# The experts' squares on VectorE, from PSUM and SBUF, in place of GpSimd

## The chip, the cores and the metric

The kernel runs on one core of a Trainium2 chip. The metric is the time of one execution on the device, in microseconds (us); shown is the median of three runs of the kernel before. The engines are TensorE (PE in the rows, its weight loads PEld), VectorE (DVE), ScalarE (ACT), GpSimd (POOL) and SyncE (SP). Each takes its instructions in the order in which they are written, and waits on semaphores.

## What is computed

One decoder layer over 16 sequences (batches) of 256 tokens with 128 channels: a selective-scan block (convolution, step sizes, 16 states, read-out), then cross-attention with 8 heads over 1024 keys, then a mixture of experts, with a layer norm over the sum behind each. The part that the change touches is the mixture of experts. Cut to what matters:

```
h = jnp.einsum('td,edw->etw', xf, W1e)      # 8 experts, 128 -> 128, for every token
a = jnp.square(jax.nn.relu(h))
y = jnp.einsum('etw,ewd->etd', a, W2e)
out = jnp.einsum('etd,te->td', y, cw)       # cw: the two largest router weights, else 0
```

## The kernel before

It is written engine by engine, with semaphores by hand. All engines run the same pipeline over iterations i = -3 to 17; the middle ones are a hardware loop. In iteration i, batch i + 2 (jf) is in the front of the scan block, batch i + 1 (js) in the scan, batch i in the attention, batch i - 1 (jx) in the experts, and batch i - 2 (jo) is stored. An iteration has eight slots, h = 0 to 7, one for each attention head; the order of each engine's work within a slot is the order of the lines in its `iteration` function. Below, "slot 5" means h == 5.

In each slot TensorE makes the score products of a head (tiles `st`, L411 to L413), the weighted sums (`gb`, L421), the head's output (`qz`, L553) and, for the head two ahead, the products from which VectorE takes the row maxima (`sm`, L433). VectorE takes the two maxima of a slot (`mx`, L957, 128 x 1024 out of PSUM), makes the next head's low part (`q_lo`), two or so scans (`hst`, L931) and additions of states (`ysum`, L942), and adds each head's output (`acc`, L1072). GpSimd prepares the scans (`db`, L803) and multiplies their results (`hc`, L810). ScalarE does the exponentials.

The experts of batch jx come in four pairs, p = 0 to 3, one in each of slots 4 to 7. For a pair:

1. TensorE makes both experts' layers, 128 x 512, into the PSUM bank `fb` (`expert_hidden`, L450 to L452, six matmuls).
2. ScalarE writes the positive part to the SBUF tile `relu` (`hidden_relu`, L659) and signals `fb_drained`.
3. GpSimd multiplies `relu` by itself into `hid` (`square`, L884) and signals `hid_ready`. In slots 4, 5 and 7 this instruction stands behind one `db` and ahead of the `hc` of that slot.
4. TensorE multiplies `hid` by the second weights (`expert_outs`, L467, eight records in the trace), into `fb` again, or for the last batch into `gb`.
5. VectorE adds the result, weighted by the router (`acc2`, shown as `acc<-fb`, L1115, four instructions), and TensorE may write `fb` anew.

On TensorE, `expert_outs` stands late in its slot: behind the first `sm` products and the head's output `qz`, and in slot 7 ahead of the second `sm` products, in the other slots behind them. For the last batch nothing else is left: TensorE makes the layer of pair p + 1 ahead of the outputs of pair p, as soon as ScalarE has read the bank (`fb_drained`), so that GpSimd's square and VectorE's additions of neighbouring pairs can overlap.

Router weights are made on VectorE in slot 4 (`den_logit`, `prob`, `above`, `tied`, and so on).

Of the kernel before, what the change touches and what calls it, by code (L numbers as in the profile page):

```python
# [25 lines left out]
PAIRS = E // 2  # L26
# [37 lines left out]
def last(j):  # L64
    return isinstance(j, int) and j == B - 1
# [31 lines left out]
def decoder(nc, d, out):  # L97
    with ExitStack() as ctx:
# [209 lines left out]
        outs_full = sem("outs_full")  # L308
        fb_drained = sem("fb_drained")
        route = sem("route")  # L310
        hid_ready = sem("hid_ready")
        acc2_added = sem("acc2_added")
        out_stored = sem("out_stored")
# [65 lines left out]
        def _(pe):  # L379
# [57 lines left out]
            def expert_hidden(jx, p):  # L437

                if p == 0:
                    pe.wait_ge(fb_drained, 6 * jx + 2)  # L440
                    pe.wait_ge(x2_lo_ready, jx + 1)
                    if isinstance(jx, int) and jx == 0:
                        pe.wait_ge(w1_lo_set, 1)
                elif last(jx):
                    pe.wait_ge(fb_drained, 6 * jx + 2 + p)
                else:
                    pe.wait_ge(acc2_added, E * jx + 2 * p)
                for e in range(2):
                    ws, hidden = slice(W * (2 * p + e), W * (2 * p + e) + W), fb[:, L * e:L * e + L]
                    mm(hidden, w1_hi[:, ws], x2_hi[:, :], start=True, stop=False)  # L450
                    mm(hidden, w1_hi[:, ws], x2_lo[:, :], start=False, stop=False)
                    m = mm(hidden, w1_lo[:, ws], x2_hi[:, :], start=False, stop=True)  # L452
                m.then_inc(hidden_full, 1)

            def expert_outs(jx, p):

                pe.wait_ge(hid_ready, PAIRS * jx + p + 1)
                if not last(jx):
                    pe.wait_ge(fb_drained, 6 * jx + 3 + p)
                elif p:  # L460
                    pe.wait_ge(acc2_added, E * jx + 2 * p)
                else:
                    pe.wait_ge(g_t_ready, B * HEADS // 2)
                for e in range(2):
                    for qt in range(QT):
                        k = H * (QT * e + qt)
                        m = mm(outs_bank(jx)[:, k:k + H], hid[:, e, 128 * qt:128 * qt + 128], w2[:, 2 * p + e, :], start=True, stop=True)  # L467
                m.then_inc(outs_full, 1)
# [13 lines left out]
            def iteration(i):  # L482
                jn, jf, js, jx = i + 3, i + 2, i + 1, i - 1
                for h in range(HEADS):
# [70 lines left out]
                        m.then_inc(z_full, 1)  # L555

                    if valid(jx) and h == 3:
                        pe.wait_ge(fb_drained, 6 * jx + 1)
                        for qt in range(QT):
                            m = mm(fb[:, E * qt:E * qt + E], x2_t[:, 128 * qt:128 * qt + 128], router_w[:, :], start=True, stop=True)  # L560
                        m.then_inc(fb_full, 1)
# [42 lines left out]
        def _(act):  # L604
# [50 lines left out]
            def hidden_relu(jx, p):  # L655
                act.wait_ge(hidden_full, PAIRS * jx + p + 1)
                if due(past := PAIRS * jx + p):
                    act.wait_ge(hid_ready, past)
                fn(relu[:, :, :], fb[:, :].rearrange("p (e t) -> p e t", e=2), ACT.Relu).then_inc(fb_drained, 1)  # L659

            def iteration(i):
                jn, jf, js, jx, jo = i + 3, i + 2, i + 1, i - 1, i - 2
# [130 lines left out]
        def _(pool):  # L793
# [18 lines left out]
            def iteration(i):  # L812
                jf, js, jx = i + 2, i + 1, i - 1
                for h in range(HEADS):
                    jd = js if h < FIRST else js + 1
                    states = [n for n in SCANS[h] if n is not None] if valid(jd) else []
                    if valid(i) and h == 3:

                        pool.wait_ge(normed[0], QT * (i + 1))
                        if due(past := QT * i):  # L820
                            pool.wait_ge(normed[1], past)
                        tt(acc[:, :, :], x1[:, :, :], bout[:, :, :], ALU.add).then_inc(acc_started, 1)
                    if 0 in states:
                        if valid(jx):
                            square(jx, h - EXPERT_SLOT)
                        drive(jd, 0)
                    for k, n in enumerate(states):
                        if n + 1 < N:
                            drive(jd, n + 1)
                        if k == 0 and n and valid(jx) and EXPERT_SLOT <= h < EXPERT_SLOT + PAIRS:  # L830
                            square(jx, h - EXPERT_SLOT)
                        if k == 0 and valid(jf) and h == 2:
                            channels(jf)
                        if k == 1 and valid(jx) and h == 3:
                            low_x2(jx)
                        if n == 0:
                            start_sum(jd)
                        if not shared(jd, n):
                            read_out(jd, n)
                    if not states and valid(jf) and h == 2:  # L840
                        channels(jf)
                    if not states and valid(jx) and h == 3:
                        low_x2(jx)
                    if not states and valid(jx) and EXPERT_SLOT <= h < EXPERT_SLOT + PAIRS:
                        square(jx, h - EXPERT_SLOT)
                    if valid(jf) and h == 5:
                        pool.wait_ge(step_w_ready, jf + 1)
                        tt(step_w[:, :, :], step_e[:, :, :], step_w[:, :, :], ALU.subtract).then_inc(step_r_ready, 1)
                        pool.wait_ge(step_s_ready, jf + 1)
                        pool.wait_ge(step_r_ready, jf + 1)  # L850
                        if due(past := N * jf):
                            pool.wait_ge(da_ready, past)
                        tt(dt[:, :, :], step_s[:, :, :], step_w[:, :, :], ALU.add).then_inc(dt_ready, 1)  # L853
                        pool.wait_ge(dt_ready, jf + 1)
                        pool.wait_ge(u_ready, jf + 1)
                        tt(dtu[:, :, :], dt[:, :, :], u[:, :, :], ALU.mult).then_inc(dtu_ready, 1)
                    if valid(jf) and h == 7:
                        pool.wait_ge(gs_ready, jf + 1)
                        if due(past := jf):
                            pool.wait_ge(y_ready, past)  # L860
                        tt(gate[:, :, :], vz[:, CT:2 * CT, :], gs[:, :, :], ALU.mult).then_inc(gate_ready, 1)
# [12 lines left out]

            def low_x2(jx):
                pool.wait_ge(x2_hi_ready, jx + 1)
                pool.wait_ge(fb_drained, 6 * jx + 1)
                tt(x2_lo[:, :], x2_t[:, :], x2_hi[:, :].bitcast(F32), ALU.subtract).then_inc(x2_lo_ready, 1)

            def square(jx, p):  # L880
                pool.wait_ge(fb_drained, 6 * jx + 3 + p)
                if due(past := PAIRS * jx + p):
                    pool.wait_ge(outs_full, past)
                tt(hid[:, :, :], relu[:, :, :], relu[:, :, :], ALU.mult).then_inc(hid_ready, 1)  # L884

            def low_weights():
                pool.wait_ge(others_loaded, OTHERS)
# [6 lines left out]
        def _(dve):  # L894
# [72 lines left out]
            def centre(k, j):  # L967
                dve.wait_ge(rstd_ready[k], j + 1)
                if due(past := QT * j):
                    dve.wait_ge(normed[k], past)  # L970
                v.scalar_tensor_tensor(shift[k][:, :], mean_var[k][:, :, 0], -1.0, rstd[k][:, :], ALU.mult, ALU.mult) \
                    .then_inc(shift_ready[k], 1)

            def convolve(jf, taps):

                dve.wait_ge(mb_drained, front_base(jf) + 1)
# [12 lines left out]
            def iteration(i):  # L989
                jf, js, jx, jo = i + 2, i + 1, i - 1, i - 2  # L990
                for h in range(HEADS):
# [26 lines left out]
                        centre(1, jx)  # L1018
                    if valid(jx) and h == EXPERT_SLOT:

                        dve.wait_ge(fb_drained, 6 * jx + 2)
                        v.tensor_scalar(den_logit[:, :, :], ex_logit[:, :, :], 1.0, None, ALU.add).then_inc(route, 1)
                        dve.wait_ge(route, ROUTE * jx + 1)
                        v.reciprocal(prob[:, :, :], den_logit[:, :, :]).then_inc(route, 1)
                        dve.wait_ge(route, ROUTE * jx + 2)
                        other = prob[:, :, :].unsqueeze(2).to_broadcast([128, QT, E, E])
                        own = prob[:, :, :].unsqueeze(3).to_broadcast([128, QT, E, E])
                        v.tensor_tensor(above[:, :, :, :], other, own, ALU.is_gt).then_inc(route, 1)
                        v.tensor_tensor(tied[:, :, :, :], other, own, ALU.is_equal).then_inc(route, 1)
# [6 lines left out]
                        v.tensor_tensor(y[:, :, :], ysum[:, :, :], gate[:, :, :], ALU.mult).then_inc(y_ready, 1)  # L1036
                    if h < HEADS - 1:
                        scan_part(0)
                    if valid_head(g + 2):
                        row_max(g + 2, 1)  # L1040
                    if valid(js) and h == 6:
# [61 lines left out]
                    if valid(jx) and EXPERT_SLOT <= h < EXPERT_SLOT + PAIRS:  # L1103
# [6 lines left out]
                        for e in range(2):  # L1110
                            if p or e:
                                dve.wait_ge(acc2_added, E * jx + 2 * p + e)
                            for qt in range(QT):
                                k = H * (QT * e + qt)
                                m = v.scalar_tensor_tensor(acc2[:, qt, :], outs_bank(jx)[:, k:k + H], top_w[:, qt, 2 * p + e:2 * p + e + 1],  # L1115
                                                           (acc2 if p or e else x2)[:, qt, :], ALU.mult, ALU.add)
                            m.then_inc(acc2_added, 1)
                    if valid(jf) and h == 5:

                        dve.wait_ge(step_e_ready, jf + 1)  # L1120
# [70 lines left out]
```

## Time and profile before

| | us |
|---|---|
| median of three runs | 1680.51 (1680.25 to 1682.29) |
| the profiled execution | 1683.22 |
| its span in the trace | 1681.4 |
| VectorE busy | 1438.8 |
| TensorE (matmul) busy | 1380.1 |
| GpSimd busy | 1089.3 |
| ScalarE busy | 888.0 |

The span is the time from the first to the last instruction in the trace; the execution's own time is a little longer. Busy times are sums over the whole span, and engines run beside each other, so that what an instruction is worth is read from the place where it stands. The granted clock of TensorE is 0.928 of full speed over the span.

### The profile page before, as it was taken

The numbers are of one execution on the slowest core, as the hardware profiler recorded it, in microseconds if no ns is written. First come the engines' busy times: TensorE is split into PE (matmuls) and PEld (weight loads), VectorE is DVE, ScalarE is ACT, GpSimd is POOL, SyncE is SP. The second block draws the span as 40 slices with busy tenths as digits, with TensorE's granted clock in tenths as the row PEclk, the third lists the DMA queues.
The fourth block names the chain that finished last, engine by engine and source line by source line (L and its number), as shares of the span: only waits on it lengthen the run. The fifth ranks groups of instructions, "written<-read, shape, count | busy, mean of one in ns | idle before, by whom it ended". The sixth has DMA issues, their size and how long they took to land.

```text
span 1681.4 us, 22367 instructions
## 1 busy us (share of the span) xinstructions
PE 1380.1 (82%) x5696; PEld 886.5 (53%) x5696; DVE 1438.8 (86%) x2308; ACT 888.0 (53%) x1978; POOL 1089.3 (65%) x701
## 2 busy tenths in 40 slices
PE   3137988888898888889888888988888887988996
PEld 2024555555564555556455555546555564655664
DVE  4989799989899898989989898998989899888553
ACT  4334655556555455655545565555556555554442
POOL 3779576767667676776767676676767677665011
PEclk9558999999899999989999998999999999999997
DMA  6030203021110302121030202003020210300000
GB/s 218 4 104 14 94 4 104 4 76 35 74 35 3 107 3 76 34 76 31 3 107 3 77 33 76 31 3 107 3 86 24 76 31 2 107 4 1 4 1 7
DMA packets 33873, 79.07 MB, mean 47 GB/s; under 512 B 4864, under 2 KB 16448, under 8 KB 33824
## 3 DMA queue, kind: packets, MB, share of 16 engines
q1 hardware_dynamic: 33376, 78.29, 14.0%
q8 instruction: 21, 0.34, 0.1%
q10 hardware_dynamic: 448, 0.20, 0.0%
q14 instruction: 28, 0.23, 0.0%
HBM read 75.86 MB, written 2.62 MB: 47 GB/s over the span
## 4 chain that ended last, share of the span: by engine, by line
DVE 37%; PE 36%; issue 19%; ACT 4%; POOL 2%; DVEq 1%; DMA 1%; ACTq 0%; SPq 0%; POOLq 0%
DVE ysum L942 10%; PE gb L421 10%; DVE hst L931 8%; DVE mx L957 6%; PE sm L433 4%; PE st L411 3%; PE st L412 3%; PE st L413 3%; PE fb L467 2%; DVE acc L1072 2%; DVE acc L1115 2%; PE qz L553 2%; ACT x L652 1%; DVE y L1036 1%; DVE vz L986 1%
## 5 line engine op out<-in xcount | busy, mean ns | idle before, releaser
L810 POOL TENSOR_TENSOR hc<-hst,c_all 128x512 f32<-128x512 f32 x248 | 394.2, 1590 | 353.9 <-DVE hst L931 353.9
L421 PE MATMUL gb<-p_t,ctx 128*97 128x512 f32 x1024 | 547.9, 617 | 0.1
L803 POOL TENSOR_TENSOR db<-dtu,b_all 128x512 f32<-128x512 f32 x256 | 411.1, 1609 | 0.2
L931 DVE TENSOR_TENSOR_SCAN hst<-da,db 128x512 f32<-128x512 f32 x256 | 385.7, 1507 | 16.1 <-issue 11.8
L632 ACT ACTIVATE p_t<-st 128x512 f32<-128x512 f32 x512 | 302.1, 590 | 151.7 <-PE st L413 144.9
L957 DVE TENSOR_REDUCE mx<-sm 128x1 fp32r<-128x1024 f32 x256 | 311.3, 1216 | 73.7 <-PE sm L433 72.5
L411 PE MATMUL st<-q_hi,key_hi 97*128 97x512 f32 x512 | 315.0, 615 | 0.8 <-issue 0.7
L942 DVE TENSOR_TENSOR ysum<-ysum,hc 128x512 f32<-128x512 f32 x256 | 263.4, 1029 | 0.1
L640 ACT ACTIVATE da<-dt,a_neg 128x255 f32<-128x255 f32 x512 | 227.4, 498 | 35.7 <-POOL dt L853 34.5
L433 PE MATMUL sm<-key_hi,q_hi 96*128 96x512 f32 x512 | 179.4, 432 | 65.3 <-DVE mx L957 62.2
L412 PE MATMUL st<-q_lo,key_hi 97*128 97x512 f32 x512 | 208.6, 407 | 0.0
L413 PE MATMUL st<-q_hi,key_lo 97*128 97x512 f32 x512 | 206.8, 404 | 0.0
L421 PEld LDWEIGHTS gb<-p_t,ctx 128*97 128x97 f32 x1024 | 161.1, 170 | 42.0 <-issue 1.6
L761 ACT ACTIVATE q_hi<-sm 1x256 fp32r<-1x256 f32 x128 | 48.2, 376 | 249.1 <-PE sm L590 249.0
L433 PEld LDWEIGHTS sm<-key_hi,q_hi 96*128 96x128 f32 x512 | 87.6, 197 | 123.0 <-DVE mx L957 59.0
L411 PEld LDWEIGHTS st<-q_hi,key_hi 97*128 97x128 f32 x512 | 100.7, 197 | 92.5 <-issue 68.2
L884 POOL TENSOR_TENSOR hid<-relu 128x512 f32<-128x512 f32 x64 | 89.4, 1397 | 74.4 <-ACT relu L659 68.4
L412 PEld LDWEIGHTS st<-q_lo,key_hi 97*128 97x128 f32 x512 | 102.1, 199 | 48.4 <-issue 45.6
L413 PEld LDWEIGHTS st<-q_hi,key_lo 97*128 97x128 f32 x512 | 100.0, 195 | 23.0
L553 PEld LDWEIGHTS qz<-wvo,g_t 97*128 97x128 f32 x512 | 76.3, 191 | 59.6 <-issue 58.0
L1015 DVE TENSOR_TENSOR q_lo<-qz,q_hi 96x256 fp32r<-96x256 f32 x128 | 52.9, 413 | 57.3 <-ACT q_hi L683 56.5
L478 PE MATMUL qz<-x_hi,wqk_hi 128*96 128x256 f32 x128 | 75.8, 592 | 28.1 <-DVE acc L1072 26.8
(138 smaller groups left out, 1989.7 us busy)
## 6 DMA issues: line engine op xcount, KB each, us to landing
b_all<-bc_rows SPq DMA_DIRECT2D x64, 512.0 KB, 6.6
c_all<-bc_rows SPq DMA_DIRECT2D x64, 512.0 KB, 7.5
x_t<-in_x_t SPq DMA_DIRECT2D x16, 128.0 KB, 2.1
x_tok<-in_x SPq DMA_DIRECT2D x16, 128.0 KB, 2.1
out<-out_tok SPq DMA_DIRECT2D x16, 128.0 KB, 4.6
w<-in_w SPq DMA_DIRECT2D x2, 512.0 KB, 7.2
p_t<-in_wq_t SPq DMA_DIRECT2D x1, 512.0 KB, 6.0
p_t<-in_wo SPq DMA_DIRECT2D x1, 512.0 KB, 7.3
```

What stands on the lines that cost most here:

```text
L411: mm(st[c % 2][:, :], key_hi[:, ks], hi, start=True, stop=False)
L412: mm(st[c % 2][:, :], key_hi[:, ks], lo, start=False, stop=False)
L413: mm(st[c % 2][:, :], key_lo[:, ks], hi, start=False, stop=True).then_inc(st_full, 1)
L421: m = mm(gb[0:CD + 1, :], ctx_1[:, kt, :], p_t[:, kt, :, :].rearrange("p a q -> p (a q)"), start=kt == 0, stop=kt == KT - 1)
L433: m = mm(sm[:, 512 * k:512 * k + 512], q_hi[0:CD, (h // 2) % 2, h % 2, 128 * qt:128 * qt + 128], key_hi[0:CD, 512 * k:512 * k + 512], star ...
L632: fn(p_t[:, CH * (h % 2) + c, :, :], st[c % 2][:, :].rearrange("p (a q) -> p a q", a=2), ACT.Exp).then_inc(p_ready, 1)
L640: m = fn(da[:, n % RING, ct, 1:L], dt[:, ct, 1:L], ACT.Exp, scale=a_neg[:, ct, n:n + 1])
L803: tt(db[:, n % RING], dtu[:, :, :], b_all[:, n:n + 1, :].to_broadcast([128, CT, L]), ALU.mult).then_inc(db_ready, 1)
L810: tt(hc[:, n % RING], hst[:, n % RING], c_all[:, n:n + 1, :].to_broadcast([128, CT, L]), ALU.mult).then_inc(hc_ready, 1)
L931: v.tensor_tensor_scan(rows, decays, drives, 0.0, ALU.mult, ALU.add).then_inc(scan_done, 1)
L942: v.tensor_tensor(ysum[:, :, :], ysum[:, :, :], hc[:, n % RING], ALU.add).then_inc(ysum_done, 1)
L957: v.tensor_reduce(mx[:, qt, CD:CD + 1], sm[:, :], AX.X, ALU.max).then_inc(max_ready, 1)
```

## The change

GpSimd's `square` is gone. VectorE has a `square` of its own, which multiplies the layer in PSUM (`fb`) by its positive part in SBUF (`relu`), which is the square of the positive part. ScalarE's positive part signals a semaphore of its own, `relu_ready`, and `fb_drained` counts two a batch in place of six. `hid_ready` now says both that the square is there and that the bank has been read; so TensorE's outputs wait for it alone, and for the last batch the next pair's layer waits for it in place of `fb_drained`.

```diff
             def expert_hidden(jx, p):
...
                 elif last(jx):
-                    pe.wait_ge(fb_drained, 6 * jx + 2 + p)
+                    pe.wait_ge(hid_ready, PAIRS * jx + p)
...
             def expert_outs(jx, p):
                 pe.wait_ge(hid_ready, PAIRS * jx + p + 1)
-                if not last(jx):
-                    pe.wait_ge(fb_drained, 6 * jx + 3 + p)
-                elif p:
+                if last(jx) and p:
                     pe.wait_ge(acc2_added, E * jx + 2 * p)
...
-                fn(relu[:, :, :], fb[:, :].rearrange("p (e t) -> p e t", e=2), ACT.Relu).then_inc(fb_drained, 1)
+                fn(relu[:, :, :], fb[:, :].rearrange("p (e t) -> p e t", e=2), ACT.Relu).then_inc(relu_ready, 1)
...
-            def square(jx, p):
-                pool.wait_ge(fb_drained, 6 * jx + 3 + p)
-                if due(past := PAIRS * jx + p):
-                    pool.wait_ge(outs_full, past)
-                tt(hid[:, :, :], relu[:, :, :], relu[:, :, :], ALU.mult).then_inc(hid_ready, 1)
...
+            def square(jx, p):
+
+                dve.wait_ge(relu_ready, PAIRS * jx + p + 1)
+                if due(past := PAIRS * jx + p):
+                    dve.wait_ge(outs_full, past)
+                v.tensor_tensor(hid[:, :, :], fb[:, :].rearrange("p (e t) -> p e t", e=2), relu[:, :, :], ALU.mult).then_inc(hid_ready, 1)
...
                     if h < HEADS - 1:
                         scan_part(0)
+                    if valid(jx) and EXPERT_SLOT <= h < EXPERT_SLOT + PAIRS and (h == EXPERT_SLOT or not last(jx)):
+                        square(jx, h - EXPERT_SLOT)
                     if valid_head(g + 2):
                         row_max(g + 2, 1)
...
                             m.then_inc(acc2_added, 1)
+                        if last(jx) and p + 1 < PAIRS:
+                            square(jx, p + 1)
```

On VectorE the square stands between the two maxima of its slot. Slot 7 of the hardware loop, before: `q_lo` is the next head's low part, `mx` the maxima, `hst` a scan (REGISTER_ALU and ISA rows are the sequencer's own).

```order
L1012 SCALAR_TENSOR_TENSOR gs<-vz,gs 128x512 [waits gs_l_ready]
L1014 REGISTER_ALU
L1015 TENSOR_TENSOR q_lo<-qz,q_hi 96x256 [waits q_hi_ready]
L954 ISA
L957 TENSOR_REDUCE mx<-sm 128x1 [waits row_full,sm_full]
L954 REGISTER_ALU
L957 TENSOR_REDUCE mx<-sm 128x1 [waits row_full,sm_full]
L922 REGISTER_ALU
L931 SCALAR_TENSOR_TENSOR hst<-da,db 128x512 [waits hc_ready,db_ready,da_ready]
```

The same place on VectorE with the change:

```order
L1006 SCALAR_TENSOR_TENSOR gs<-vz,gs 128x512 [waits gs_l_ready]
L1008 REGISTER_ALU
L1009 TENSOR_TENSOR q_lo<-qz,q_hi 96x256 [waits q_hi_ready]
L941 ISA
L944 TENSOR_REDUCE mx<-sm 128x1 [waits row_full,sm_full]
L963 REGISTER_ALU
L966 TENSOR_TENSOR hid<-fb,relu 128x512 [waits outs_full,relu_ready]
L941 REGISTER_ALU
L944 TENSOR_REDUCE mx<-sm 128x1 [waits row_full,sm_full]
L909 REGISTER_ALU
L918 SCALAR_TENSOR_TENSOR hst<-da,db 128x512 [waits hc_ready,db_ready,da_ready]
```

The square has come in behind the slot's first maximum and ahead of its second; nothing else moved there.

For the last batch, VectorE's rows before are additions alone (`acc<-gb` is the weighted output of a pair), here the second half of pair 0, pair 1 and the first half of pair 2:

```order
L1115 SCALAR_TENSOR_TENSOR acc<-gb,top_w,acc 128x128 [waits acc2_added]
L1115 SCALAR_TENSOR_TENSOR acc<-gb,top_w,acc 128x128
L1115 SCALAR_TENSOR_TENSOR acc<-gb,top_w,acc 128x128 [waits acc2_added,route,outs_full]
L1115 SCALAR_TENSOR_TENSOR acc<-gb,top_w,acc 128x128
L1115 SCALAR_TENSOR_TENSOR acc<-gb,top_w,acc 128x128 [waits acc2_added]
L1115 SCALAR_TENSOR_TENSOR acc<-gb,top_w,acc 128x128
```

The same pairs with the change:

```order
L1111 SCALAR_TENSOR_TENSOR acc<-gb,top_w,acc 128x128 [waits acc2_added]
L1111 SCALAR_TENSOR_TENSOR acc<-gb,top_w,acc 128x128
L966 TENSOR_TENSOR hid<-fb,relu 128x512 [waits outs_full,relu_ready]
L1111 SCALAR_TENSOR_TENSOR acc<-gb,top_w,acc 128x128 [waits acc2_added,route,outs_full]
L1111 SCALAR_TENSOR_TENSOR acc<-gb,top_w,acc 128x128
L1111 SCALAR_TENSOR_TENSOR acc<-gb,top_w,acc 128x128 [waits acc2_added]
L1111 SCALAR_TENSOR_TENSOR acc<-gb,top_w,acc 128x128
L966 TENSOR_TENSOR hid<-fb,relu 128x512 [waits outs_full,relu_ready]
```

The square of pair p + 1 stands behind the additions of pair p. On TensorE the order of the last batch is unchanged, and the first matmul of a pair's layer has another wait; with the change, from the layer of pair 2 on (`fb<-x,w` the layer, `gb<-w,hid` the outputs of pair 1):

```order
L451 MATMUL fb<-x_hi,w_hi 128x256 [waits hid_ready]
L452 MATMUL fb<-x_lo,w_hi 128x256
L453 MATMUL fb<-x_hi,w_lo 128x256
L451 MATMUL fb<-x_hi,w_hi 128x256
L452 MATMUL fb<-x_lo,w_hi 128x256
L453 MATMUL fb<-x_hi,w_lo 128x256
L466 MATMUL gb<-w,hid 128x128 [waits acc2_added,hid_ready]
```

The layer of pair 2 stood at this place behind `fb_drained` before; it stands behind the square of pair 1 now.

## Rows read from the trace of the kernel before

**Rows 1.** The page's busy times: engine, us busy (share of span), instructions.
```profile
PE 1380.1 (82%) x5696; PEld 886.5 (53%) x5696; DVE 1438.8 (86%) x2308; ACT 888.0 (53%) x1978; POOL 1089.3 (65%) x701
```
**Rows 2.** The page's chain that ended last, shares of the span by engine.
```profile
DVE 37%; PE 36%; issue 19%; ACT 4%; POOL 2%; DVEq 1%; DMA 1%; ACTq 0%; SPq 0%; POOLq 0%
```
**Rows 3.** VectorE by line: durations ns min/median/max, first and last start us, forms.
```profile
L1007 DVE TENSOR_TENSOR x_lo<-mb,x_hi x16: 424/424/426, 109.5 to 1561.9; 128x256 fp32r<-128x256 f32 x16
...
L957 DVE TENSOR_REDUCE mx<-sm x256: 1202/1212/1226, 112.6 to 1631.7; 128x1 fp32r<-128x1024 f32 x128
...
L942 DVE TENSOR_TENSOR ysum<-ysum,hc x256: 654/667/1792, 41.6 to 1554.3; 128x512 f32<-128x512 f32 x128
```
**Rows 4.** Timeline, slot 7: start us, us, engine, line, names, [idle before <- releaser].
```profile
788.53 0.62 PE L433 MATMUL sm<-key_hi,q_hi 96*128 96x512 f32 x2
...
789.19 1.23 DVE L957 TENSOR_REDUCE mx<-sm 128x1 fp32r<-128x1024 f32 x1
...
790.29 1.06 PE L467 MATMUL fb<-w,hid 128*128 128x128 f32 x8
...
791.85 1.23 DVE L957 TENSOR_REDUCE mx<-sm 128x1 fp32r<-128x1024 f32 x1 [1.44 <-PE sm L433]
```
**Rows 5.** Timeline, slot 5, GpSimd, VectorE and TensorE.
```profile
764.28 1.95 POOL L884 TENSOR_TENSOR hid<-relu 128x512 f32<-128x512 f32 x1
...
765.32 1.46 DVE L942 TENSOR_TENSOR ysum<-ysum,hc 128x512 f32<-128x512 f32 x1
...
766.36 1.15 PE L467 MATMUL fb<-w,hid 128*128 128x128 f32 x8 [0.61 <-POOL hid L884]
...
766.70 1.21 DVE L957 TENSOR_REDUCE mx<-sm 128x1 fp32r<-128x1024 f32 x1
```
**Rows 6.** Timeline, slot 4 of two batches (751 us and 848 us).
```profile
751.44 0.29 DVE L1028 TENSOR_TENSOR above<-prob 128x128 f32<-128x128 f32 x1
...
848.81 1.04 POOL L884 TENSOR_TENSOR hid<-relu 128x512 f32<-128x512 f32 x1 [0.29 <-ACT relu L659]
...
848.88 1.12 DVE L1028 TENSOR_TENSOR above<-prob 128x128 f32<-128x128 f32 x1
...
851.39 0.72 PE L433 MATMUL sm<-key_hi,q_hi 96*128 96x512 f32 x2 [0.67 <-DVE mx L957]
```
**Rows 7.** Timeline, VectorE in slot 6 and at the start of slot 7.
```profile
779.23 0.43 DVE L1044 TENSOR_TENSOR res<-mb,x_tok 128x256 f32<-128x256 f32 x1 [0.20 <-PE mb L541]
...
784.99 0.42 DVE L1007 TENSOR_TENSOR x_lo<-mb,x_hi 128x256 fp32r<-128x256 f32 x1 [1.26 <-ACT x_hi L678]
```
**Rows 8.** Chain of waits through the last batch: start us, us, what.
```profile
1663.95 0.58 PE fb L450
...
1665.60 1.72 PE gb L467 x8
...
1671.71 1.14 PE gb L467 x8
```
**Rows 9.** Timeline of the last batch, TensorE and VectorE.
```profile
1670.03 0.37 PE L450 MATMUL fb<-x_hi,w_hi 128*128 128x256 f32 x1
...
1670.70 0.28 PE L452 MATMUL fb<-x_hi,w_lo 128*128 128x256 f32 x1
...
1675.45 1.25 DVE L1115 SCALAR_TENSOR_TENSOR acc<-gb,top_w,acc 128x128 f32<-128x128 f32 x4 [1.31 <-PE gb L467]
```
**Rows 10.** Who waited for GpSimd's square: us in total, times.
```profile
  PE fb L467: 7.5, 13
```
**Rows 11.** Stretches: A:B us, then each engine's busy us, PEclk, DMA.
```profile
653.90:752.30 98.40, 85.50 (x356) 55.15 (x355) 87.99 (x144) 54.88 (x124) 68.70 (x45) 0.95 0.15 49
752.30:848.80 96.50, 83.96 (x356) 53.94 (x355) 87.39 (x141) 54.75 (x124) 67.54 (x44) 0.96 0.13 42
744.50:751.50 7.00, 7.00 (x19) 4.68 (x20) 4.36 (x8) 0.99 (x3) 5.90 (x4) 0.51 0.68 184
261.90:1434.50 1172.60, 1015.48 (x4248) 653.13 (x4247) 1059.05 (x1719) 657.76 (x1477) 817.43 (x529) 0.96 0.14 48
```

More of the change, by code:

```diff
@@ L310, in decoder @@
         route = sem("route")
+        relu_ready = sem("relu_ready")
         hid_ready = sem("hid_ready")
@@ L439, in expert_hidden @@
                 if p == 0:
-                    pe.wait_ge(fb_drained, 6 * jx + 2)
+                    pe.wait_ge(fb_drained, 2 * jx + 2)
                     pe.wait_ge(x2_lo_ready, jx + 1)
@@ L457, in expert_outs @@
                 pe.wait_ge(hid_ready, PAIRS * jx + p + 1)
-                if not last(jx):
-                    pe.wait_ge(fb_drained, 6 * jx + 3 + p)
-                elif p:
+                if last(jx) and p:
                     pe.wait_ge(acc2_added, E * jx + 2 * p)
-                else:
+                elif last(jx):
                     pe.wait_ge(g_t_ready, B * HEADS // 2)
@@ L557, in iteration @@
                     if valid(jx) and h == 3:
-                        pe.wait_ge(fb_drained, 6 * jx + 1)
+                        pe.wait_ge(fb_drained, 2 * jx + 1)
                         for qt in range(QT):
@@ L823, in iteration @@
                     if 0 in states:
-                        if valid(jx):
-                            square(jx, h - EXPERT_SLOT)
                         drive(jd, 0)
@@ L829, in iteration @@
                             drive(jd, n + 1)
-                        if k == 0 and n and valid(jx) and EXPERT_SLOT <= h < EXPERT_SLOT + PAIRS:
-                            square(jx, h - EXPERT_SLOT)
                         if k == 0 and valid(jf) and h == 2:
@@ L843, in iteration @@
                         low_x2(jx)
-                    if not states and valid(jx) and EXPERT_SLOT <= h < EXPERT_SLOT + PAIRS:
-                        square(jx, h - EXPERT_SLOT)
                     if valid(jf) and h == 5:
@@ L876, in low_x2 @@
                 pool.wait_ge(x2_hi_ready, jx + 1)
-                pool.wait_ge(fb_drained, 6 * jx + 1)
+                pool.wait_ge(fb_drained, 2 * jx + 1)
                 tt(x2_lo[:, :], x2_t[:, :], x2_hi[:, :].bitcast(F32), ALU.subtract).then_inc(x2_lo_ready, 1)
-            def square(jx, p):
-                pool.wait_ge(fb_drained, 6 * jx + 3 + p)
-                if due(past := PAIRS * jx + p):
-                    pool.wait_ge(outs_full, past)
-                tt(hid[:, :, :], relu[:, :, :], relu[:, :, :], ALU.mult).then_inc(hid_ready, 1)
             def low_weights():
@@ L1019, in iteration @@
                     if valid(jx) and h == EXPERT_SLOT:
-                        dve.wait_ge(fb_drained, 6 * jx + 2)
+                        dve.wait_ge(fb_drained, 2 * jx + 2)
                         v.tensor_scalar(den_logit[:, :, :], ex_logit[:, :, :], 1.0, None, ALU.add).then_inc(route, 1)
```

## The prediction

> **What bounds the kernel now.** I read the page's busy times first, then the chain of waits, then the timeline of one iteration slot by slot. VectorE is busy 1438.8 of 1681.4 us, 86% [rows 1], and the change gives it 64 more instructions (16 batches by four pairs). That alone does not decide: the chain that ended last lies 37% on VectorE and 36% on TensorE, and 2% on GpSimd [rows 2]. So the two hand the chain to each other, and each square has to be judged in its own slot. In slots 4 and 7 TensorE leads: in slot 7 the second maximum has waited 1.44 us for TensorE [rows 4]. From slot 5 to the middle of slot 6 VectorE runs without a gap and leads. GpSimd, which loses 64 instructions, is hardly on the chain; it matters where its reading of SBUF holds up VectorE.
>
> **The length of a square on VectorE.** No row shows a 128x512 product of PSUM and SBUF. The nearest are x_lo, a 256-column operation of one PSUM and one SBUF tile at 424 ns, and the maximum, 1024 columns out of PSUM at 1212 ns [rows 3]. Between them a column costs (1212 - 424)/768 = 1.03 ns, so 512 columns take 424 + 256 x 1.03 = 687 ns. Back to back the next instruction starts 0.08 us before the end (ysum from 765.32 for 1.46 us ends at 766.78, the maximum behind it starts at 766.70 [rows 5]), so an occupied VectorE loses 0.61 us. From below the cost is 0.654 us, the shortest ysum of the same size; from above 1.46 us, a ysum that GpSimd held up [rows 3, 5]. I take 0.69: x_lo never leaves 424 to 426 in 16 cases though GpSimd works beside it.
>
> The Trainium skill has a rule on this (SBUF — State Buffer, section "Who interferes with whom"): a VectorE instruction with two SBUF inputs contends with a GpSimd instruction that reads SBUF, one with at most one SBUF input outside the two-port modes does not. By that rule the square keeps 0.69 us; without it, at 1.46 us, the sum is that of the third rival below.
>
> **Slot 4: 0, and a gain in some batches.** TensorE begins its second sm products only when the first maximum has been read, and they take 0.72 us [rows 6]; VectorE has to wait for them between the maxima anyway, so the square is covered. Something goes: in six of the 16 batches GpSimd's square (848.81) begins just ahead of VectorE's `above` (848.88), which takes 1.12 us in place of 0.29 as in the batch ahead of it; TensorE's second sm products then wait 0.67 us for the first maximum [rows 6]. That wait stands in five of the six. Without GpSimd's square I count 5 x 0.67 = -3.4 us. Bounds: 0 to -4.2 (5 x 0.83, all that `above` gets shorter).
>
> **Slot 5: a small gain.** Before, ysum takes 1.46 us beside GpSimd's square, against a median of 667 ns [rows 3, 5]. GpSimd's next work there, the read-out hc, waits for the scan that ysum follows, so ysum gets through at 0.66: -0.80. The square adds 0.61 behind it. Net -0.19 a batch, on the chain, for 14 batches: -2.7 us. (The last two batches have no scans beside them.) The square ends at 766.6 and not at 766.23, so TensorE's outputs start some 0.4 us later; the maximum behind them is not waited for by then, and the outputs' reader on VectorE comes 2 us later. Bounds: 0, if TensorE's delay eats it, and -0.8, if the square hid.
>
> **Slot 6: 0.** Square and second maximum come behind the scan block's y, and delay `res` by 0.61 less its wait of 0.20, so by 0.4 us. The work that hides this is ScalarE's: VectorE waits 1.26 us for it before x_lo [rows 7]. If that cover were gone, 14 x 0.4 = 5.6 us.
>
> **Slot 7: the loss.** The first maximum can't start before TensorE's sm products, which end at 789.15; it runs from 789.19 to 790.42 [rows 4]. Before, GpSimd had long made its square, and TensorE went on to the outputs at 790.29 without a wait. Now the square runs from 790.34 (790.42 less 0.08) to 791.03. The handoff to TensorE takes 0.13 us in slot 5 (GpSimd's square ends at 766.23, the outputs start at 766.36), and a block of outputs that starts after a wait takes 1.15 in place of 1.06 us [rows 4, 5]. The outputs end at 791.16 + 1.15 = 792.31 in place of 791.35: 0.96 us later. What is queued behind them on TensorE is the second sm products, for which VectorE's second maximum waits: that 1.44 us wait covers the square on VectorE, not TensorE's delay. So 0.96 us goes to the chain in each of 14 batches (the last two have no maxima in this slot): +13.4 us. Bounds: 14 x 0.7 = 9.8, if the restart costs nothing, and 14 x 1.1 = 15.4.
>
> **The last batch.** Nothing covers anything here. The layer of pair 1 waits for the square of pair 0, not for ScalarE: a handoff and 0.69 us, +0.8. The square of pair p + 1 stands behind the additions of pair p, and the next layer waits for it, and the outputs stand behind that layer. So where a pair before was additions of 1.25 us and outputs of 1.14 to 1.72 us [rows 8, 9], the square (0.61 and a 0.13 handoff) and a layer now stand between them, twice. A layer takes 0.95 us at the full clock (1670.03 to 1670.98 [rows 9]) and 1.65 at the half clock (1663.95 to 1665.60 [rows 8]). That is 2 x 1.7 = 3.4 or 2 x 2.4 = 4.8 us. The last square adds 0.6. At the full clock 0.8 + 3.4 + 0.6 = 4.8, less 0.6 for outputs that before ran partly at the half clock; at the half clock 6.2 and up to 0.8 more for the outputs. I take +5.5, bounds 4.2 to 7.0.
>
> **The sum.** 13.4 - 2.7 - 3.4 + 5.5 = +12.8 us. The profiled execution took 1683.22, so 1696.0; the median of the runs is 2.71 us lower, and from there it is 1680.51 + 12.8 = 1693.3 us. Removed waits of TensorE on fb_drained and GpSimd's 64 places count nothing: hc in slot 7 comes earlier, but its readers wait for later work.
>
> **Rivals.** *No change: TensorE's delay is covered.* If what follows slot 7 waited for something else than the second maximum, its 13.4 us would go: -2.7 - 3.4 + 5.5 = -0.6, 1679.9 us. For it: VectorE idles 1.44 us there. Against it: that idle ends with TensorE's products, right behind the delayed outputs.
>
> *Faster: the quicker square frees TensorE.* Place: slot 5, where TensorE waits for GpSimd's square 13 times, 7.5 us in all [rows 10]. Were VectorE's square ready when TensorE comes there, and also in slot 7, the gain would be 7.5 + 3.4, and with 4.2 lost at the end -6.7, 1673.8 us. It decides if the square ends before 766.2 and 790.3. Against it: in both slots VectorE comes to the square only later than that. The Trainium skill's advice (GPSIMD Reference, section "Engine selection") speaks for it: elementwise work belongs on VectorE, as GpSimd is about twice as slow for two inputs. The rows bear out the direction alone: 1.04 us undisturbed [rows 6] against my 0.69.
>
> *Much slower: the square itself is held up.* At 1.46 us it costs 0.77 more in slot 7 and slot 5, 14 x 1.54 = 21.6, and in slot 4 0.77 less 0.2 of remaining cover, 8.0; with the sum above 42.4, 1722.9 us. Against it: the constancy of x_lo.
>
> *The clock falls otherwise.* Batches differ: 98.40 us against 96.50, and before slot 4 of the longer one TensorE was granted 0.51, its 1.2 GHz level, throughout, after a wait [rows 11]. The mean over the twelve from 261.9 to 1434.5 is 97.72. If all became short, 12 x 1.22 = 14.6 us would go: 12.8 - 14.6 = -1.8, 1678.7 us. If all became long, 12 x 0.68 = 8.2 more, 1701.5. Nothing in the change steers this.
>
> **How the numbers follow.** Forecast 0.72, covered 0.10, faster 0.06, held up 0.04, clock to the short side 0.08. The forecast's own range: low 9.8 - 2.7 - 4.2 + 4.2 = 7.1 less 4 for the clock (a third or so of either end of that rival), 1683.6; high 15.4 - 0 - 0 + 7.0 = 22.4 and 4, 1706.9. I give 1682 to 1706, which leaves out the faster and held-up cases and part of the two others. About 0.2%, 3.4 us, is what a measurement of this kernel tells from no change. Covered and short clock fall mostly within it, some of the latter below: faster 0.09, same 0.13, slower 0.78.
>
> **What would show it.** Right: the square at 0.69 us in every slot; in slot 7 TensorE's outputs waiting some 0.7 us for VectorE's square; ysum in slot 5 at 0.66; `above` at 0.29 in all batches; res later but x_lo still waiting; the end, from the first layer of the last batch on, 5.5 us longer. Wrong: a square of over 1 us, a wait in slot 7 that the next maximum doesn't inherit, or a batch whose period moves by another amount than +0.77 (0.96 less 0.19) apart from the clock.

## The result and the profile after the change

The changed kernel takes 1696.7 us (median of four runs, 1693.6 to 1698.8), the kernel before 1680.5 us (1680.3 to 1682.3): a ratio of 1.0092, 95% interval 1.0077 to 1.0107. It is 16.2 us slower; the prediction was 12.8 us, 1693.3 us, with a range of 1682 to 1706. The profiled executions differ by 14.6 us (1697.8 against 1683.2) and by 14.5 us in their spans, and this difference is taken apart here.

The page's busy times and chain of the changed kernel, to be read against [rows 1, 2]:

```profile
span 1695.9 us, 22267 instructions
PE 1385.6 (82%) x5696; PEld 892.4 (53%) x5696; DVE 1451.0 (86%) x2372; ACT 887.8 (52%) x1978; POOL 1005.9 (59%) x637
DVE 37%; PE 35%; issue 19%; ACT 5%; POOL 2%; DVEq 1%; DMA 0%; ACTq 0%; SPq 0%; POOLq 0%
```

VectorE got 64 more instructions, and its busy time rose by 12.2 us only; the 64 squares alone are 43.5 us, or 38.4 where each overlaps its neighbour by 0.08 us. So its other instructions together took some 26 us less than before. The shares of the chain hardly moved. Neither view says where the time is lost; the square's own rows do. First its durations (ns, min/median/max), then who waited for it (us, times):

```profile
L966 DVE TENSOR_TENSOR hid<-fb,relu x64: 676/680/691, 263.9 to 1687.1; 128x512 f32<-128x512 f32 x64
...
  PE fb L466: 20.5, 28
  PE fb L451: 5.3, 3
```

The square is 0.68 us in every one of 64 places. TensorE's outputs wait for it 28 times, in slots 5 and 7, where they waited 13 times and 7.5 us for GpSimd's [rows 10]. Slot 7 of the batch that answers to [rows 4]:

```profile
790.76 0.66 DVE L1006 SCALAR_TENSOR_TENSOR gs<-vz,gs 128x512 f32<-128x512 f32 x1
...
792.41 1.23 DVE L944 TENSOR_REDUCE mx<-sm 128x1 fp32r<-128x1024 f32 x1 [0.66 <-PE sm L434]
...
793.55 0.68 DVE L966 TENSOR_TENSOR hid<-fb,relu 128x512 f32<-128x512 f32 x1
...
794.29 1.16 PE L466 MATMUL fb<-w,hid 128*128 128x128 f32 x8 [0.61 <-DVE hid L966]
...
795.20 0.71 PE L434 MATMUL sm<-key_hi,q_hi 96*128 96x512 f32 x2
...
795.95 1.23 DVE L944 TENSOR_REDUCE mx<-sm 128x1 fp32r<-128x1024 f32 x1 [1.72 <-PE sm L434]
```

From the first maximum to the second it is 795.95 - 792.41 = 3.54 us; before it was 791.85 - 789.19 = 2.66. The same 0.87 us stands in all 14 batches that have maxima there (0.87 to 0.89). Slots 5 and 6 of that batch, against [rows 5, 7]:

```profile
768.74 0.66 DVE L929 TENSOR_TENSOR ysum<-ysum,hc 128x512 f32<-128x512 f32 x1
768.90 1.63 POOL L809 TENSOR_TENSOR hc<-hst,c_all 128x512 f32<-128x512 f32 x1 [1.17 <-DVE hst L918]
769.32 0.68 DVE L966 TENSOR_TENSOR hid<-fb,relu 128x512 f32<-128x512 f32 x1
769.92 1.21 DVE L944 TENSOR_REDUCE mx<-sm 128x1 fp32r<-128x1024 f32 x1
770.06 1.16 PE L466 MATMUL fb<-w,hid 128*128 128x128 f32 x8 [0.88 <-DVE hid L966]
...
782.77 0.41 DVE L1040 TENSOR_TENSOR res<-mb,x_tok 128x256 f32<-128x256 f32 x1
...
788.21 0.42 DVE L1001 TENSOR_TENSOR x_lo<-mb,x_hi 128x256 fp32r<-128x256 f32 x1 [1.04 <-ACT x_hi L677]
```

Apart from the square, VectorE's instructions stand in the same order in both kernels, so each start can be set against its like. A row of the table is the time from one start to another on VectorE, in us, summed over twelve batches (from the first `tied` to the thirteenth). "(both)" is a prediction for a row together with the one above it, and empty cells were not predicted apart; the last column sets s7_early, an experiment below, against before:

| stretch, 12 batches | before | after | difference | predicted | s7_early |
|---|---|---|---|---|---|
| slot 5, scan to second maximum | 37.5 | 35.1 | -2.5 | -2.3 | -2.4 |
| slot 6, to the maximum behind the square | 41.0 | 48.2 | +7.2 | | +7.2 |
| slot 6, from there to x_lo | 85.7 | 78.5 | -7.2 | (both) 0 | -7.2 |
| x_lo to slot 7's first maximum | 50.5 | 50.4 | -0.1 | 0 | 0.0 |
| slot 7, first to second maximum | 32.0 | 42.5 | +10.5 | +11.5 | 0.0 |
| slot 4, prob to tied (`above`) | 9.3 | 6.6 | -2.6 | | -3.3 |
| slot 4, tied to second maximum | 32.8 | 35.1 | +2.3 | (both) -2.7 | -1.2 |
| slots 2 and 3, to prob of slot 4 | 434.8 | 437.9 | +3.1 | 0 | +2.8 |
| all else | 447.5 | 447.5 | 0 | 0 | 0.0 |
| twelve batches | 1171.0 | 1181.7 | +10.7 | +6.5 | -4.2 |

Of the five batches in which the prediction gains 0.67 us in slot 4, four have their long `above` inside these twelve, so its -3.4 us is -2.7 here.

The rest of the span: -0.4 us up to the first `tied`, -3.1 from the thirteenth to the last, and +7.2 from the last `tied` to the end (19.1 to 26.3 us). The end as stretches (us, then each engine's busy us, TensorE's granted clock, DMA), of before and then of after, each from the last batch's `above`; below the second stand rows of after's timeline in that stretch:

```profile
1662.09:1681.40 19.31, 10.30 (x56) 9.22 (x55) 9.04 (x33) 3.67 (x8) 4.16 (x4) 0.68 0.03 8
```

```profile
1669.34:1695.90 26.56, 13.31 (x56) 11.83 (x55) 10.56 (x37) 3.67 (x8) 0.00 (x0) 0.50 0.02 6
...
1676.48 0.68 DVE L966 TENSOR_TENSOR hid<-fb,relu 128x512 f32<-128x512 f32 x1
1677.22 0.58 PE L451 MATMUL fb<-x_hi,w_hi 128*128 128x256 f32 x1 [1.94 <-DVE hid L966]
...
1678.66 1.91 PE L466 MATMUL gb<-w,hid 128*128 128x128 f32 x8
...
1680.61 1.25 DVE L1111 SCALAR_TENSOR_TENSOR acc<-gb,top_w,acc 128x128 f32<-128x128 f32 x4 [3.45 <-PE gb L466]
1681.78 0.68 DVE L966 TENSOR_TENSOR hid<-fb,relu 128x512 f32<-128x512 f32 x1
```

Additions, square, layer and outputs now stand one behind another: 5.30 us from square to square, at the 1.2 GHz level (0.50) throughout.

### The profile page after: what moved, and what is told of

Same layout as the page of the kernel before. It is cut to its first block, busy times and chain, and to the rows that moved or that the text cites. A ratio compares the mean times of both kernels' runs of the same rounds, so it can differ in the third digit from the quotient of the medians.

```text
span 1695.9 us, 22267 instructions
## 1 busy us (share of the span) xinstructions
PE 1385.6 (82%) x5696; PEld 892.4 (53%) x5696; DVE 1451.0 (86%) x2372; ACT 887.8 (52%) x1978; POOL 1005.9 (59%) x637
## 4 chain that ended last, share of the span: by engine, by line
DVE 37%; PE 35%; issue 19%; ACT 5%; POOL 2%; DVEq 1%; DMA 0%; ACTq 0%; SPq 0%; POOLq 0%
DVE ysum L929 10%; PE gb L422 9%; DVE hst L918 9%; DVE mx L944 6%; PE sm L434 4%; PE st L412 3%; PE st L413 3%; PE st L414 3%; PE fb L466 3%; DVE acc L1068 2%; DVE acc L1111 2%; ACT x L651 1%; PE mb L597 1%; DVE y L1030 1%; ACT da L639 1%
## 5 line engine op out<-in xcount | busy, mean ns | idle before, releaser
L802 POOL TENSOR_TENSOR db<-dtu,b_all 128x512 f32<-128x512 f32 x256 | 416.9, 1632 | 2.9 <-POOL dtu L849 2.4
L929 DVE TENSOR_TENSOR ysum<-ysum,hc 128x512 f32<-128x512 f32 x256 | 255.3, 997 | 0.1
L477 PE MATMUL qz<-x_hi,wqk_hi 128*96 128x256 f32 x128 | 78.2, 611 | 28.2 <-DVE acc L1068 26.8
L466 PE MATMUL fb<-w,hid 128*128 128x128 f32 x480 | 66.2, 281 | 20.5 <-DVE hid L966 20.5
```

What stands on the lines that cost most here:

```text
L802: tt(db[:, n % RING], dtu[:, :, :], b_all[:, n:n + 1, :].to_broadcast([128, CT, L]), ALU.mult).then_inc(db_ready, 1)
L929: v.tensor_tensor(ysum[:, :, :], ysum[:, :, :], hc[:, n % RING], ALU.add).then_inc(ysum_done, 1)
```

## The experiments

Three theories were set against each other. *Place*: the loss is TensorE's wait in slot 7, which the second maximum inherits, and the serial order at the end. *Load*: VectorE is 86% busy and pays for each instruction wherever it stands. *Clock*: the loss is TensorE's lower clock level, which the change moves. Ratios are to the kernel before, timed beside them on the same chip (its medians: 1680.8, 1680.5 and 1682.1 us for the three groups of four). The edits are shown shortened, against the changed kernel unless another is named; `...` marks what is left out.

**s7_gpsimd**: the square of slot 7 alone back on GpSimd.

```
  GpSimd, iteration:
+     if valid(jx) and h == HEADS - 1 and not last(jx): square(jx, h - EXPERT_SLOT)   # relu * relu
  VectorE, iteration:
-     ... and (h == EXPERT_SLOT or not last(jx)):
+     ... and (h == EXPERT_SLOT or not last(jx)) and not (h == HEADS - 1 and not last(jx)):
```

> After, but in slot 7 (pair 3) of all batches except the last the square is back on GpSimd, from the positive part in SBUF alone; slots 4 to 6 and the last batch stay on VectorE. Place theory (the loss is TensorE's wait in slot 7, which VectorE's second maximum inherits): the 14 steps of 0.87 us between the two maxima of slot 7 go, 12.2 us, so 1696.7 - 12.2 = 1684.5 us; gs takes 1.46 us again and costs nothing, as the first maximum then waits less for TensorE. Load theory (VectorE is 86% busy and pays for every instruction, wherever it stands): 14 x 0.61 = 8.5 us go, but gs gets 14 x 0.80 longer again, so 1699 us. Clock theory (the loss is TensorE's half clock, which comes oftener since the change): no gain of the square's size, 1692 to 1699 us.

Measured: 1682.8 us, ratio 1.0011 (1.0001 to 1.0021). `gs` went back to 1.46 us and slot 7 back to its length of before. The load theory's 1699 us and the clock theory's 1692 or more are out.

**s7_early**: VectorE keeps the square of slot 7, but ahead of the first maximum.

```
+     if valid(jx) and h == HEADS - 1 and not last(jx): square(jx, h - EXPERT_SLOT)
      if valid_head(g + 2): row_max(g + 2, 0)
...
-     if ... EXPERT_SLOT <= h < EXPERT_SLOT + PAIRS and (h == EXPERT_SLOT or not last(jx)):
+     if ... EXPERT_SLOT <= h < HEADS - 1 and (h == EXPERT_SLOT or not last(jx)):
          square(jx, h - EXPERT_SLOT)
```

> After, but in slot 7 VectorE's square stands ahead of the first maximum in place of behind it; it stays on VectorE, with as many instructions. Place theory: in slot 7 VectorE waits 0.66 us for TensorE's products before the first maximum, since gs has become 0.80 us shorter; the square of 0.61 us fits into that wait, is ready before TensorE reaches the outputs, and the 0.87 us between the maxima goes in 14 batches: 1684.5 us. Load theory: the same instructions, the same time, 1695 to 1698 us. Clock theory: 1692 to 1699 us.

Measured: 1680.4 us, ratio 1.0000 (0.9987 to 1.0014). Its slot 7:

```profile
785.03 0.66 DVE L1006 SCALAR_TENSOR_TENSOR gs<-vz,gs 128x512 f32<-128x512 f32 x1
...
785.95 0.67 DVE L966 TENSOR_TENSOR hid<-fb,relu 128x512 f32<-128x512 f32 x1
...
786.68 1.23 DVE L944 TENSOR_REDUCE mx<-sm 128x1 fp32r<-128x1024 f32 x1
...
787.79 1.06 PE L466 MATMUL fb<-w,hid 128*128 128x128 f32 x8
...
789.35 1.23 DVE L944 TENSOR_REDUCE mx<-sm 128x1 fp32r<-128x1024 f32 x1 [1.44 <-PE sm L434]
```

The square fills the wait ahead of the first maximum, TensorE does not wait for it, and the second maximum again comes 2.67 us behind the first. The place theory holds, but the kernel gained 16 us where it promised 12; early_pad asks why.

**early_double**: s7_early with two idle copies on VectorE where the square stood in after.

```
+     if valid(jx) and h == HEADS - 1 and not last(jx):
+         for k in (0, 1): v.tensor_scalar(spare[k], relu, 1.0, None, ALU.mult)
      if valid_head(g + 2): row_max(g + 2, 1)
```

> s7_early with two more VectorE instructions in slot 7 of all batches but the last, behind the first maximum, where the square stood in after: two copies of the positive part into spare tiles, 0.44 us each by the like step_w, 0.72 us together as they follow one another. No engine waits for them. Place theory: VectorE waits 1.44 us for TensorE there, so they cost nothing: 1680 us as s7_early, and the second maximum waits about 0.7 us. Load theory: 14 x 0.72 = 10 us more, 1690 us.

Measured: 1680.1 us, ratio 0.9995 (0.9983 to 1.0007).

```profile
784.81 1.23 DVE L945 TENSOR_REDUCE mx<-sm 128x1 fp32r<-128x1024 f32 x1
785.95 0.53 DVE L1039 TENSOR_SCALAR spare<-relu 128x512 f32<-128x512 f32 x1
786.40 0.41 DVE L1040 TENSOR_SCALAR spare<-relu 128x512 f32<-128x512 f32 x1
787.47 1.23 DVE L945 TENSOR_REDUCE mx<-sm 128x1 fp32r<-128x1024 f32 x1 [0.66 <-PE sm L435]
```

Some 0.8 us of VectorE's time at the very place of the square cost nothing, as no engine waits for them: the wait shrinks from 1.44 to 0.66 us and the second maximum stays where it was, 2.66 us behind the first. This parts VectorE's time from TensorE's delay.

**two_sbuf**: the square takes both inputs out of SBUF.

```
-     v.tensor_tensor(hid, fb, relu, ALU.mult)
+     v.tensor_tensor(hid, relu, relu, ALU.mult)
```

> After, but VectorE squares the positive part with itself, both inputs out of SBUF, where after has the layer out of PSUM for one; place and order as in after. In slots 5, 6 and 7 GpSimd has an instruction of its own beside every square. Theory of the held-up square (the PSUM input is what keeps the 64 squares at 676 to 691 ns): beside GpSimd they take up to 1.46 us, 0.77 more; in slots 5 and 7 that is on the chain, 14 x 1.54 = 21.6 us, in slot 6 it is hidden: 1718 us; slot 4, with no GpSimd beside it, stays near 0.66. Rival (an operand in PSUM makes no difference): about 0.66 us in every slot and 1696 us.

Measured: 1724.4 us, ratio 1.0263 (1.0238 to 1.0288). Slot 5 of one batch, and the square's durations:

```profile
L966 DVE TENSOR_TENSOR hid<-relu x64: 675/765/1756, 264.4 to 1712.9; 128x512 f32<-128x512 f32 x64
...
777.38 1.62 POOL L809 TENSOR_TENSOR hc<-hst,c_all 128x512 f32<-128x512 f32 x1 [1.16 <-DVE hst L918]
777.81 1.75 DVE L966 TENSOR_TENSOR hid<-relu 128x512 f32<-128x512 f32 x1
779.48 1.21 DVE L944 TENSOR_REDUCE mx<-sm 128x1 fp32r<-128x1024 f32 x1
```

Beside GpSimd's read-out the square takes 1.75 us in slot 5 and as much in slot 6; in after it took 0.68 us beside the same read-out. The prediction's upper bound of 1.46 us was too low. In slot 7 it took 0.75 to 0.77 us, in slot 4, with nothing on GpSimd beside it, 0.68. The length follows GpSimd's instruction: the read-out above ends at 779.00 us, 1.19 after the square's start, and the square 0.56 later; in slot 7 GpSimd's `db` has 0.20 us left when the square begins, and the square again ends 0.55 behind it. So the total came near the 1718 us expected in part for another reason: slot 7 grew by 1.0 us in twelve batches, not by 0.77 a batch, and the stretch from slot 5's second maximum to x_lo, which was to hide its share, by 17.2. The Trainium skill's rule (SBUF — State Buffer, section "Who interferes with whom"), that a VectorE instruction with two SBUF inputs contends with GpSimd's reading of SBUF and one with a single SBUF input, outside the two-port modes, does not, is borne out on both sides here: 1.75 against 0.68 us.

**outs_later**: TensorE makes slot 7's second products ahead of the outputs.

```
+     if valid_head(g + 2) and h == HEADS - 1: row_scores(g + 2, nh, 1)
      if valid(jx) and EXPERT_SLOT <= h < EXPERT_SLOT + PAIRS:
          ... expert_outs(jx, h - EXPERT_SLOT)
-     if valid_head(g + 2) and h == HEADS - 1: row_scores(g + 2, nh, 1)
```

> After, but in slot 7 TensorE makes the second sm products ahead of the outputs of pair 3, not behind them; the square stays behind the first maximum. Place theory: the second maximum then waits only for the products, about 0.85 us behind the end of the first, so at least the 0.87 us that after lost between the maxima goes, and TensorE does not stand still while VectorE squares: 14 x 0.87 = 12 us, 1684.5 us or less. Rival: what stands behind on TensorE (the next batch's layers, the last scores of the slot) is as urgent as the products, and TensorE's delay is only handed on: 1690 to 1697 us.

Measured: 1666.5 us, ratio 0.9906 (0.9885 to 0.9926).

```profile
781.00 0.68 DVE L966 TENSOR_TENSOR hid<-fb,relu 128x512 f32<-128x512 f32 x1
...
781.14 0.73 PE L434 MATMUL sm<-key_hi,q_hi 96*128 96x512 f32 x2
...
781.74 1.16 PE L466 MATMUL fb<-w,hid 128*128 128x128 f32 x8
781.91 1.22 DVE L944 TENSOR_REDUCE mx<-sm 128x1 fp32r<-128x1024 f32 x1 [0.23 <-PE sm L434]
```

Square and products run side by side. The second maximum comes 2.05 us behind the first, 1.5 us sooner than in after, and twelve batches got 26.8 us shorter (1181.7 to 1154.9), so nothing behind gives it back. Of this 17.7 us lies between the two maxima and 5.4 in slot 4 behind `tied`; the kernel gained well over the 12 us that were the least expected. **before_outs_later** makes the same edit in the kernel before:

> The kernel before, squares on GpSimd, with the one edit of outs_later: in slot 7 TensorE makes the second sm products ahead of the outputs of pair 3. It parts the gain of that order from the change. In before VectorE waits 1.44 us for the products behind the outputs, in outs_later 0.23 us with a square of 0.61 us in the gap; so the second maximum comes some 0.6 us earlier than in before, with or without the square, 14 x 0.6 = 8.4 us. Theory that the order alone gains: 1672 us, and the way from there to outs_later's 1666.5 us is slot 5, above and the clock. Rival, that the order gains only since VectorE has the square: 1680 us.

Measured: 1670.9 us, ratio 0.9940 (0.9920 to 0.9960). The order alone gains 7.3 us in twelve batches between the two maxima.

**tail_gpsimd** gives the last batch's squares back to GpSimd, and **tail_first** leaves them on VectorE but ahead of the additions.

```
  tail_gpsimd: the four squares from VectorE to GpSimd where last(jx), and TensorE's expert_hidden there:
-     pe.wait_ge(hid_ready, PAIRS * jx + p)
+     pe.wait_ge(relu_ready, PAIRS * jx + p)
  tail_first, VectorE:
+     if last(jx) and p + 1 < PAIRS: square(jx, p + 1)
      for e in range(2): ... acc2 ...
-     if last(jx) and p + 1 < PAIRS: square(jx, p + 1)
```

> After, but in the last batch all four squares are back on GpSimd with the waits of before (the layer waits for the positive part, not for the square). Place theory: from the last batch's above to the end it takes 19.3 us again in place of 26.6, 7.2 us less, 1689.5 us. A rival, that the tail got longer mostly by the half clock it falls into (0.50 throughout, against 0.68 before) and that this comes from the steady batches ahead of it: the clock stays at 0.50 and only the serial steps at that clock go, about 5 us, 1691.5 us.

Measured: 1691.0 us, ratio 1.0063 (1.0042 to 1.0084). From `tied` to the end 19.5 us, 6.9 less than in after; 19.3 was forecast.

> After, but in the last batch VectorE's square of pair p + 1 stands ahead of the additions of pair p. Theory (serial order: square behind 1.25 us of additions, layer behind the square): the layer of the next pair starts 1.2 us earlier and the additions lie beside it, so 2 x 1.2 us go, the last square gains nothing; the tail from above to the end 24.0 us in place of 26.6, 1694 us. Rival (the half clock is what makes the tail long): the tail stays over 26 us.

Measured: 1696.1 us, ratio 1.0094 (1.0076 to 1.0112). The trace shows the gain, 23.5 us from `tied` to the end in place of 26.3: square at 1680.28, layer at 1681.03, additions beside it, and 4.24 us from square to square in place of 5.30. Of the 2.9 us some 0.95 is the last outputs, 1.13 us in place of 2.08 at a granted clock of 1.00. The medians of the whole run, 0.6 us apart, do not show it.

**early_tail_gpsimd** joins s7_early and tail_gpsimd, **outs_later_tail_gpsimd** joins outs_later and tail_gpsimd, and **early_tail_outs_later** joins all three.

> Squares of slots 4 to 7 on VectorE, that of slot 7 ahead of the first maximum, and the four of the last batch on GpSimd with the waits of before: the two edits that were tried apart, together. If the two losses lie apart and add up, s7_early's 1680.4 us less the tail's 6 to 7 us: 1674 us, and 0.4% faster than before. Rival, the tail's length hangs on the clock phase in which the steady batches leave it: 1677 to 1681 us, no difference from before.

Measured: 1675.5 us, ratio 0.9967 (0.9955 to 0.9979). The two losses lie apart and add up.

> outs_later with the four squares of the last batch back on GpSimd. The tail from above to the end takes 19.5 us in place of outs_later's 23.9: 4.4 us less, 1662 us. Rival: the tail's length follows the clock phase and gives 1666 us again.

Measured: 1659.9 us, ratio 0.9880 (0.9859 to 0.9900), the lowest median here.

> outs_later_tail_gpsimd with the square of slot 7 ahead of the first maximum, not behind it. With the products ahead of the outputs nothing urgent waits for the square any more, so its place should be indifferent: 1662 us, within 2 us of outs_later_tail_gpsimd. If place still mattered (0.23 us of waiting are left before the second maximum, 14 x 0.23), up to 3 us less.

Measured: 1661.6 us, ratio 0.9883 (0.9864 to 0.9902), not to be told from the one above. The place of the square has become indifferent.

**early_pad**: s7_early with four reductions ahead of slot 7's second maximum.

```
+     for k in range(4): v.tensor_reduce(spare[:, k:k + 1], relu, AX.X, ALU.max)
      if valid_head(g + 2): row_max(g + 2, 1)
```

> s7_early with four reductions of the positive part into spare columns ahead of the second maximum in slot 7; nothing waits for them but VectorE. At an estimated 0.57 us each by the 1024-column maximum's 1.21 they take 2.3 us, 0.86 more than the 1.44 us wait there, so a batch becomes as much longer as by after's wait in slot 7, with no engine waiting for the square. It asks for the 4 us by which s7_early gained more than 14 x 0.87. Straight theory: 1680 + 14 x 0.86 = 1692 us. Clock theory (a batch of that length puts TensorE's half clock where the first maximum of slot 4 waits 0.9 us for its products): 4 us more, 1696 us, with that wait in most batches.

Measured: 1700.9 us, ratio 1.0111 (1.0092 to 1.0130), more than either theory.

```profile
794.06 1.23 DVE L945 TENSOR_REDUCE mx<-sm 128x1 fp32r<-128x1024 f32 x1
795.20 2.46 DVE L1040 TENSOR_REDUCE spare<-relu 128x1 f32<-128x512 f32 x4
797.58 1.21 DVE L945 TENSOR_REDUCE mx<-sm 128x1 fp32r<-128x1024 f32 x1
```

The two maxima are 3.51 us apart, nearly as in after, with no engine waiting for slot 7's square. Twelve batches grew by 16.2 us, and only 10.2 of it lies between these maxima. Another 3.8 us lies between `tied` and the second maximum of slot 4, and 2.4 us in slots 2 and 3. Against s7_early, after has 3.5 us more in the first of these places too. What happens there, in after, as a stretch and a row of the timeline:

```profile
748.10:755.00 6.90, 6.90 (x20) 4.58 (x19) 4.42 (x9) 1.21 (x3) 5.75 (x4) 0.51 0.70 179
...
756.11 1.23 DVE L944 TENSOR_REDUCE mx<-sm 128x1 fp32r<-128x1024 f32 x1 [0.89 <-PE sm L434]
```

TensorE is busy without a gap but granted 0.51, its 1.2 GHz level, up to the slot's products, and the first maximum waits 0.89 us for them. Over the first 13 batches these waits sum to 8.0 us in after, 7.7 in early_pad, 4.1 in s7_early and 6.0 in before. The traces let wait and clock be set side by side: in these four, where the granted clock over the 7 us ahead of `tied` was 0.76, the first maximum did not wait (one of after's apart, 0.23 us); where it was 0.52 to 0.62, it waited 0.15 to 1.19 us. It waits in 8 of the 13 batches in before, 11 in after, 7 in s7_early and 11 in early_pad. In slot 2 the first maximum shows the same; two batches of after, stretch and row:

```profile
722.10:726.10 4.00, 2.56 (x9) 2.05 (x10) 2.83 (x7) 3.25 (x8) 2.71 (x3) 0.77 0.00 0
...
726.07 1.23 DVE L944 TENSOR_REDUCE mx<-sm 128x1 fp32r<-128x1024 f32 x1 [1.07 <-PE sm L434]
```

```profile
919.40:923.40 4.00, 2.20 (x10) 1.44 (x10) 3.54 (x7) 2.51 (x6) 2.71 (x3) 1.00 0.00 0
...
923.41 1.23 DVE L944 TENSOR_REDUCE mx<-sm 128x1 fp32r<-128x1024 f32 x1 [0.37 <-PE sm L434]
```

Over twelve batches these waits are 8.2 us in before and 10.6 in after, but also 10.6 in s7_early, whose batches are shorter than those of before. So in early_pad a batch made longer cost more than its length, in places where the granted clock was low; the growth of slots 2 and 3 in after is not of this kind, as s7_early shares it. Why the low stretch falls where it does, and whether the clock is the whole of it, no run here settles.

## Why the prediction was right, and where not

- *The square, 0.69 us everywhere*: 0.676 to 0.691 us. Right, and with one input in PSUM as the reason: two_sbuf takes it away, and in slots 5 and 6 the square becomes 1.75 us.
- *Slot 7, 0.96 us in 14 batches, +13.4*: 0.87 us, 14 x 0.87 = 12.2. The mechanism was right to the instruction; of the size, the handoff from square to outputs was 0.06 us (794.23 to 794.29) and not 0.13.
- *Slot 5, -0.19 a batch*: -0.20. ysum at 0.66 us, as said.
- *Slot 6, nothing*: +7.2 and -7.2 us. The waits hid it as said: the 0.20 us before `res` went, and that before x_lo shrank from 1.26 to 1.04 us.
- *Slot 4, -3.4*: this step failed. `above` did become shorter, -2.6 us in twelve batches, though not at 0.29 in all: two batches show 0.97 and 1.03 us, beside GpSimd's `db`. (One of the prediction's six long ones had stood beside `db` already, 1.02 us before.) But the prediction took TensorE's second products to be waiting for the first maximum. In after it is often the first maximum that waits for TensorE's products, and +2.3 us behind `tied` took nearly all of it back. In s7_early, where it waits in fewer batches, the two rows together gain 4.5 us.
- *The last batch, +5.5 (4.2 to 7.0)*: +7.2, mis-sized and above its bound. The steps of the half-clock sum came as priced (2.33 and 2.73 us for the two pairs against 2.4), but the prediction averaged over the two clock levels, and the low one held to the end: the last square with outputs of 2.08 us cost 1.45 us and not 0.6.
- *"Nothing in the change steers" the clock*: this fell. The waits for TensorE's products at the low clock moved by some 2 us in slot 4 (6.0 to 8.0) and in slot 2 (8.2 to 10.6), and early_pad against s7_early shows that a longer batch alone moves those of slot 4 (4.1 to 7.7). The -3.1 us between the thirteenth `tied` and the last go the other way; about 1.5 of it came with GpSimd's square, which had held up `tied` in two batches (1.12 us, 0.28 in after), and the rest was not taken apart.

Not foreseen at all was `gs`: GpSimd's square of slot 7 had held it up too (ns, min/median/max, of before and of after):

```profile
L1012 DVE SCALAR_TENSOR_TENSOR gs<-vz,gs x16: 658/1459/1744, 37.7 to 1469.8; 128x512 f32<-128x512 f32 x16
```

```profile
L1006 DVE SCALAR_TENSOR_TENSOR gs<-vz,gs x16: 656/659/1746, 37.7 to 1480.2; 128x512 f32<-128x512 f32 x16
```

Its 0.80 us changed nothing in after, since the first maximum, which did not wait in [rows 4], then waits 0.66 us for TensorE. This is the room into which s7_early puts the square. The sum came near since the misses partly cancel: slot 7 came 1.2 us smaller, the end 1.7 us larger, slot 4 some 3 us worse, and slots 2 and 3 another 3, against -3.1 us in the last batches. That it lies so close is in part luck.

## What to carry to other kernels

When work moves to another engine, look not at that engine's load but at who waits for the result and what stands behind the waiting instruction on *its* queue: 0.68 us of VectorE in a wait of 1.44 us still cost 0.87 us a batch, because TensorE stood still in front of the products that ended that wait. Then turn the order round: either the new work goes into a wait that lies ahead of its reader, or the reader goes behind what the new owner needs; here that, with the last batch's squares back on GpSimd, made a loss of 0.9% into a gain of 1.2%, of which the new order of TensorE alone gives half. Keep the old engine where nothing else runs, as in the last batch.

## What was unexpected of the hardware

A VectorE product of 512 columns whose inputs both come from SBUF took 1.75 us beside a GpSimd product that had 1.19 us still to run, and 0.75 beside one that had 0.20, against 0.68 us in both places with one input in PSUM; GpSimd's square beside VectorE's `gs` took 1.49 to 1.69 us in s7_gpsimd, against 1.04 in the last batch of before, beside additions that read PSUM. And in early_pad a batch made 0.85 us longer at one place (10.2 over 12) became 1.35 us longer in all (16.2 over 12).
